# Order of steps in the first maxima, and value visits, of a five-layer-pair transformer kernel

### Which function is being tuned?

```python
x = attn_tok(x)                      # 512 image tokens, no mask, qkv bias, output bias, layer norm
h = concat(x, txt)                   # 512 + 32 = 544 tokens
h += attn_a0(ln(h)); h += hash_ffn(ln(h))          # causal, with a position bias from cosines and sines
h += attn_a1(ln(h)); h  = ffn_1(...)               # causal, polynomial weights in place of a softmax
h += attn_w2(ln(h)); h  = top1_ffn(attn_a2(...))   # w2: 16 heads of 64, soft mask; a2: no mask, biases
h += attn_a3(ln(h)); out = h + moe(ln(h))          # a3: causal, gated values

def attn(x, Wqkv, Wo):               # for each head
    q, k, v = split(x @ Wqkv + b)
    s = q @ k.T * scale              # masked in the causal layers
    p = exp(s - max(s)); return ((p @ v) / sum(p)) @ Wo + bo
```

### Which lines change?

Seven edits. (1) The value sums of a key block, which come in up to two parts, stay one visit only where the attention is causal and not wide (a0, a1, a3); elsewhere each part is a visit of its own. (2) The `bias` step stands among the steps of the first maxima, not in group 1. (3) The second dense half also stands there, in tok, a2 and a3. (4) Fillers stand only at the reuse of banks of a first dense half, 3 each. (5) GpSimd sets the ones rows of the keys first, and then zeroes the values; a semaphore of its own tells of the values. (6) In tok the output weights are loaded with the first inputs, ahead of the rows; they were in the later prefetch. (7) The bias step waits for those weights alone.

```diff
 
 
-def attention_order(wide, poly, bias, heads, nch, nqch, parts, in_prob, in_smax, tail_queries, folded):
+def attention_order(wide, poly, bias, heads, nch, nqch, parts, in_prob, in_smax, tail_queries, folded, joined):
 
 
...
         first = ahead(0)
         two = 2 * len(stacks(0, 0))
-        rest = [("value", t, 0) for t in range(2, nch)]
+        rest = [("value", t, 0) for t in range(2, nch)] + ([("bias",)] if folded else [])
+        second_half = [("dense", side, 1) for side in sides]
         steps += [("value", t, 0) for t in range(2)] + first[:two]
-        steps += mixed(first[two:], rest)
+        steps += mixed(first[two:], rest + ([] if poly or bias else second_half))
         deferred = [] if poly else [("mrow", 0, 2)]
         waiting, due, since, to_norm, to_mask = [], [], 0, [], []
...
 
             others = ahead(g + 1) if g + 1 < groups else []
-            if g == 0:
-                others[6:6] = [("dense", side, 1) for side in sides]
+            if g == 0 and (poly or bias):
+                others[6:6] = second_half
             main = mixed(probs, others)
             for s in main:
...
                     steps += deferred
                     deferred = [] if poly else [("mrow", g + 1, 2)]
-                if g == 1 and t == 1 and h == 0 and folded:
-                    steps.append(("bias",))
                 since += 1
                 if waiting and not poly and since >= 2 and (t < nch - 1 or g + 1 == groups or nqch > 4 and not poly):
...
                 if h + in_prob[t] == heads:
                     to_mask = [("mask", g, t)] if poly else []
-                    waiting.append([s for part in range(parts[t]) for s in sums(g, t, part)])
+                    visits = [sums(g, t, part) for part in range(parts[t])]
+                    waiting += [[s for each in visits for s in each]] if joined else visits
                     since = 0
         steps += to_mask
...
         in_prob[tail_keys] = heads
     steps = attention_order(wide, poly, bias, heads, nch, nqch, [len(q_pieces(t)) for t in range(nch)],
-                            in_prob, in_smax, tail_queries, bv_out is not None)
+                            in_prob, in_smax, tail_queries, bv_out is not None, hard)
 
     def rows_of(t, h=None):
...
         values_read, values_ready, gate_ready = sem("values_read"), sem("values_ready"), sem("gate_ready")
         maxes_taken = sem("maxes_taken")
+        values_zeroed = sem("values_zeroed") if not wide else None
         prefix_ready = sem("prefix_ready") if poly else None
         tails_zeroed, q_tails_ready, k_tails_ready = (sem(k) for k in ("tails_zeroed", "q_tails_ready", "k_tails_ready")) \
...
 
                     for earlier in place[use][3]:
-                        if no < first_av and not bias and kind_of[earlier][0] == "dense":
+                        if no < first_av and not bias and kind_of[earlier][0] == "dense" and nth[earlier] == 1:
                             if x_ready and x_ready.banks and not idled:
                                 pe.wait_ge(*x_ready.banks)
                             idled = True
-                            keep_busy(pe, env, RING, 6 if nth[earlier] == KC else 3)
+                            keep_busy(pe, env, RING, 3)
                         pe.wait_ge(last_reader[kind_of[earlier]], nth[earlier])
                 if kind == "bias":
-                    if prefetch:
-                        pe.wait_ge(prefetched, 16 * len(prefetch))
+                    wait_for(pe, "out_weights")
                     for mc in range(KC):
                         for part in range(groups):
...
                     act.wait_ge(*ready(use))
                     if not wide:
-                        act.wait_ge(set_up, 1)
+                        act.wait_ge(values_zeroed, 1)
                     per = BANK // HD2 if wide else NH
                     act.activation(value[rows, t, w * per:w * per + per, 0:hd],
...
                 if poly:
                     chain(pool.memset(halves[:, :], 0.5))
-                chain(pool.memset(value[:, :, :, :], 0.0))
-                chain(pool.memset(value[:, :, :, HD:HD + 1], 1.0))
                 pool.memset(maxes[:, :, :], 0.0).then_inc(set_up, 1)
                 pool.wait_ge(set_up, 1)
-            for tail in tail_buffers:
-                pool.memset(tail[:, :, :, :].bitcast(F32), 0.0).then_inc(tails_zeroed, 1)
-            if spread is not None:
-                every_head = c16("ident")[:, P - TAIL:P].unsqueeze(1).to_broadcast([P, heads, TAIL])
-                pool.tensor_copy(spread[:, :, :], every_head).then_inc(tails_zeroed, 1)
-            if tails_set:
-                pool.wait_ge(tails_zeroed, tails_set)
             for i in range(2):
                 if bias:
...
                 elif not wide and not poly and i == 0:
                     pool.memset(kst[i][MAX_ROW:MAX_ROW + MAX_PARTS, :, :].bitcast(F32), 1.0).then_inc(set_up, 1)
-                else:
-                    continue
-                pool.wait_ge(set_up, i + 2)
+                if bias or not wide and not poly and i == 0:
+                    pool.wait_ge(set_up, i + 2)
+                if not wide and i == 0:
+                    chain(pool.memset(value[:, :, :, :], 0.0))
+                    chain(pool.memset(value[:, :, :, HD:HD + 1], 1.0))
+                    pool.sem_inc(values_zeroed, 1)
+                    for tail in tail_buffers:
+                        pool.memset(tail[:, :, :, :].bitcast(F32), 0.0).then_inc(tails_zeroed, 1)
+                    if spread is not None:
+                        every_head = c16("ident")[:, P - TAIL:P].unsqueeze(1).to_broadcast([P, heads, TAIL])
+                        pool.tensor_copy(spread[:, :, :], every_head).then_inc(tails_zeroed, 1)
+                    if tails_set:
+                        pool.wait_ge(tails_zeroed, tails_set)
 
             for g in range(1, groups if paired else 0):
...
                     src = ps[rows, place[use][0], 0:NH * hd].rearrange("p (h d) -> p h d", h=NH)
                     dst = value[rows, t, :, 0:hd]
+                    if t == 0:
+                        dve.wait_ge(values_zeroed, 1)
                     bias_row = row(bv)[rows, :].rearrange("p (h d) -> p h d", h=NH)
                     if gate:
...
 
         late = [(consts[:, first_consts:], a["consts"][:, first_consts:]), (ab[:, :], a["alpha_beta"]),
-                (h[:, :, S_IMG:T], a["txt"]), weights("tok")[1]]
+                (h[:, :, S_IMG:T], a["txt"])]
         late_tables = [(stacks[k][:, :, :, :], a[f"stack_{k}"]) for k in STACKS if k != "p"]
 
...
             loads = [("x", h[:, :, 0:S_IMG], a["x"]), ("keys_queries", w[:, :, 0:2 * D], w_in[:, :, 0:2 * D]),
                      ("vectors", vectors[:, :], a["vectors"]), ("consts16", consts16[:, :], a["consts16"]),
-                     ("values", w[:, :, 2 * D:3 * D], w_in[:, :, 2 * D:3 * D]), ("rows", rows[:, :], a["rows"]),
-                     ("consts", consts[:, 0:first_consts], a["consts"][:, 0:first_consts])]
+                     ("values", w[:, :, 2 * D:3 * D], w_in[:, :, 2 * D:3 * D]), ("consts", consts[:, 0:first_consts], a["consts"][:, 0:first_consts]),
+                     ("out_weights", *weights("tok")[1]), ("rows", rows[:, :], a["rows"])]
             arriving = {what: sem(f"arrived_{what}") for what, _, _ in loads}
             arriving["picks"] = stacks_loaded
```

### What does the profiler show before the change?

How to read it: one execution, slowest core, us unless ns; L and a number is a source line. 1 busy time by engine, 2 the same in 40 slices (tenths; PEclk the granted TensorE clock), 3 DMA queues, 4 the chain that set the end, 5 groups by cost and what they waited for, 6 DMA issues and landing times. The chain is left out here.

```text
span 1261.0 us, 18081 instructions; the slowest of 8 cores (1244.7 to 1261.0 us)
## 1 busy us (share of the span) xinstructions
PE 1167.6 (93%) x7244; PEld 844.7 (67%) x7244; DVE 528.6 (42%) x1053; ACT 541.2 (43%) x993; POOL 232.2 (18%) x246
## 2 busy tenths in 40 slices
PE   6998999898898998999999998999999999899998
PEld 3545777677656565566666666666678997566887
DVE  4752444124542232455445235553323113652654
ACT  3673555422573453444444433455323333444432
POOL 3301100000320000044444622200001220420000
PEclk9999999999898998999999997998999999987999
DMA  6300000230101005000000012000023800002342
GB/s 188 93 1 13 30 2 1 86 99 2 41 2 56 7 20 152 1 1 1 1 1 1 1 31 103 1 1 1 1 106 111 321 34 1 1 1 78 108 150 76
DMA packets 24182, 60.56 MB, mean 48 GB/s; under 512 B 5768, under 2 KB 15520, under 8 KB 21028
## 3 DMA queue, kind: packets, MB, share of 16 engines
q1 hardware_dynamic: 19844, 37.30, 9.1%
q0 software_dynamic: 4256, 22.11, 5.1%
HBM read 68.05 MB, written 0.28 MB: 54 GB/s over the span
## 5 line engine op out<-in xcount | busy, mean ns | idle before, releaser
L1369 DVE TENSOR_REDUCE a_maxes<-banks 128x1 f32<-128x544 f32 (+4 forms) x148 | 96.0, 676 | 74.3 <-PE banks L784 31.1
L1152 ACT ACTIVATE a_prob<-banks 128x544 f32<-128x544 f32 (+5 forms) x168 | 85.4, 524 | 93.6 <-PE banks L784 55.0
L1003 PE MATMUL banks<-a_qst,a_kst 98*128 98x272 f32 (+14 forms) x400 | 101.1, 343 | 9.4 <-ACT a_qst L1176 4.5
L1003 PEld LDWEIGHTS banks<-a_qst,a_kst 98*128 98x128 f32 (+2 forms) x400 | 66.8, 207 | 44.2 <-issue 24.7
L1152 ACT ACTIVATE w_prob<-banks 128x544 f32<-128x544 f32 (+1 forms) x80 | 49.7, 621 | 79.0 <-PE banks L784 78.0
L1257 POOL TENSOR_TENSOR w_ksum<-w_ksum,w_prob 128x544 f32<-128x544 f32 (+1 forms) x48 | 64.4, 1341 | 44.8 <-ACT w_prob L1152 42.0
L1369 DVE TENSOR_REDUCE w_maxes<-banks 128x1 f32<-128x544 f32 (+1 forms) x80 | 55.2, 722 | 40.9 <-PE banks L955 40.4
L1262 POOL TENSOR_TENSOR a_o<-a_osum,a_inv 128x544 f32<-128x544 f32 (+1 forms) x16 | 19.2, 1201 | 275.3 <-ACT a_inv L1187 275.3
L1030 PE MATMUL banks<-a_prob,a_value 128*32 128x272 f32 (+10 forms) x928 | 67.1, 390 | 2.6 <-DVE a_prob L1394 2.3
L955 PE MATMUL banks<-a_kst,a_qst 96*128 96x272 f32 (+3 forms) x224 | 66.0, 380 | 3.7 <-POOL a_kst L1224 1.0
L784 PE MATMUL banks<-consts 128*128 128x128 bf16 (+4 forms) x352 | 64.0, 228 | 0.0
(11 more groups left out here) (405 smaller groups left out, 2611.5 us busy)
## 6 DMA issues: line engine op xcount, KB each, us to landing
f_w_sb<-in_f_w SPq DMA_DIRECT2D x8, 1024.0 KB, 6.9
f_w<-in_f_w SPq DMA_DIRECT2D x16, 256.0 KB, 9.0
m_w2b<-in_f_w SPq DMA_DIRECT2D x8, 512.0 KB, 4.7
w_qkv_sb<-in_w_qkv SPq DMA_DIRECT2D x2, 1536.0 KB, 14.2
wqkv<-in_a_qkv SPq DMA_DIRECT2D x3, 768.0 KB, 4.8
wo<-in_a_o SPq DMA_DIRECT2D x4, 512.0 KB, 5.7
f_rw_sb<-in_f_rw SPq DMA_DIRECT2D x2, 1024.0 KB, 10.7
f_sw_sb<-in_f_sw SPq DMA_DIRECT2D x3, 512.0 KB, 4.9
```

Source lines behind the costliest of these rows:

```text
L1003: mm = pe.matmul(ps[:, bank, at:at + v - u], kst2[g % k_bufs][0:k, stack_of(h), a:a + P], qst2[g % 2][0:k, h, u:v], start=not wide and h = ...
L1152: act.activation(dst, src, func, **args)\
L1369: dve.tensor_reduce(maxes[lo:P, t, h:h + k], src, op=ALU.max, axis=axis)\
```

### What were the times without the change?

| what | value |
|---|---|
| time, median of 3 runs | 1262.44 us (1260.65 to 1279.84) |
| the profiled execution | 1262.88 us; span of its slowest core 1261.0 us |
| spans of the 8 cores | 1244.7 to 1261.0 us |
| granted TensorE clock, mean of a core | 0.955 to 0.967 |
| TensorE (PE) busy | 1167.6 us (93%), 7244 matmuls |
| TensorE weight loads (PEld) busy | 844.7 us (67%) |
| VectorE (DVE), ScalarE (ACT), GpSimd (POOL) busy | 42%, 43%, 18% |
| constant matmuls of `keep_busy` (L140) | 239, 62.3 us |

### What did the forecast say?

TensorE, busy 93% of the span, was taken to bound the kernel. The gains summed to 6.5 us, a third was given back, and 4.5 us off 1262.4 gave 1258 us, range 1251 to 1265 (8 times in 10).

### Did it help?

The changed kernel takes 1248.14 us (median of 4 runs) against 1263.43 us before, beside it. One execution of each kernel (1308.37 and 1279.84 us) was in a slower state, which the ratio leaves out; three of the experiments' profiles show a clock of 0.81 on two or four cores between 129 and 291 us, outside every stretch that the experiments compare. The profiled execution took 1246.96 us.

The account below looks back on a forecast made before the run.

Parts of the forecast that it names:

- the sum: Total of the forecast gains over a3, a2 and tok, 6.5 us, before a third was given back.
- the third: Share of the 6.5 us given back for a lower granted TensorE clock, leaving 4.5 us.
- the clock term: Whole kernel: TensorE with fewer gaps gets a lower clock, so a third of the 6.5 us gain is given back.
- the value visits at 0.5 us: Separate value visits change only a2, as tok has one part a visit, and give perhaps 0.5 us.
- The bias step's TensorE work stays: Moving the bias step to the first maxima leaves its TensorE work as it was; no gain counted.
- the second dense half: Moved into the first maxima, it fills TensorE's waits: 2.5 us for a3, 2 us for a2, 0.5 us for tok.
- the ones rows and the fillers: Ones rows first removes a2's wait of 0.96 us for them; the fillers dropped save nothing.
- tok: The attention where the second dense half, moved into the first maxima, was to gain 0.5 us.

### Why was the prediction wrong?

It forecast 1258 us, and the kernel took 1248.1. The direction was right. The gain was more than three times the forecast one, and the main reason is the clock.

**The main cause** is the splitting of a2's value visits, through TensorE's clock. a2's value sums now come mostly in bursts of eight matmuls (as the trace counts them) with scores between them, in place of sixteen in a row. That edit alone, made to the kernel before, shortened the stretch of a2's copies (from ScalarE's first to its last copy of a group's value sums out of PSUM) from 73.3 to 66.8 us (mean of 8 cores). The clock loss of that stretch, its length times one minus the granted clock, fell from 8.3 to 1.9 us. With the way to that stretch from the attention before, a2 fell by 7.0 us. Joining the visits again in the changed kernel took 7.2 us back. That is about half of the 13.7 us by which the mean span of the cores fell. With all edits the stretch takes 63.1 us and loses 0.2. Over the whole kernel the clock loss fell from 48.9 to 34.5 us a core. By stages, a2 gained 12.0 us where the sum had 3.5 (before the third was given back), a3 3.1 where it had 2.5, tok lost about 1, and the rest lost 0.3.

**Step that failed, first: the sign of the clock term.** The prediction gave a third of its gain back, "because a TensorE with fewer gaps is granted a lower clock", and leaned on a row with TensorE busy 9.63 of 10 us at a clock of 0.66. That row was read backwards. The clock fell (core 6 of the kernel before) after 5 us with TensorE busy only 3.14, and in the 10.2 us at half clock that followed it was busy 9.91, with matmuls that take longer at that clock: on core 0 sixteen value sums in a row took 2.04 us at half clock and 1.12 at full. With 24 score matmuls added to the same stretch of the kernel before, the loss fell from 8.3 to 4.9 us, and the stretch from 73.3 to 71.0. This agrees with the Trainium skill, "TensorE: Matmul & The Clock Gate", Part 1: the throttled clock is the default, "and activity releases the throttle". But the trace does not show it everywhere: in the program's first 10 us (core 6 before) TensorE was busy 1.30 us and the granted clock read 1.00. The sign is not the whole miss: with nothing given back the forecast would have been 1255.9 us, still 7.8 above the measured time.

**Step that failed, second: the value visits at 0.5 us.** This is the step that missed most of the size. No row stood behind the 0.5. TensorE's waits are short there (none over 0.6 us in the stretch before), and the sum left out that the same matmuls in another order can run at another clock. In the stretch of copies they measured 6.5 us alone, and 4.8 us when they were joined again in the changed kernel (7.0 and 7.2 us with the way to it).

**Step that failed, third: the bias step priced at nothing ("The bias step's TensorE work stays").** Its 16 matmuls of one column each are 1.9 us of work and moved from a2's copies to its first maxima. Put back there in the changed kernel it cost the copies 5.2 us, while their clock loss grew by 4.1, and saved 3.1 us ahead of them. Net, moving it out gained 2.1 us in a2, which the sum had at nothing. In tok, moving it with its weights gained nothing.

**Right in kind: the second dense half.** The forecast was 2.5 us in a3, from filled waits. Between a2's last and a3's first copy it measured 3.6 us alone and 3.4 us when put back, with 2.4 and 2.9 us of clock loss in them. So the gain has a clock part that the forecast did not have. TensorE's waits on the tail copy and on the query rows fell from 6.2 to 3.6 us. In a2 the forecast was 2 us: its way to the first copy and its copies came to 149.7 us with the half put back and 149.4 us with the change, and to 160.9 with the half moved alone against 161.4 before, so there it gave 0.3 to 0.5 us.

**Right in the trace: the ones rows and the fillers.** The wait of 0.96 us for the ones rows is gone, though no run shows what that was worth, and the count of filler matmuls is 239 in both kernels.

**tok** was forecast to gain 0.5 us and lost about 1: its first copy comes 3.4 us later, and its copies take 2.4 us less. The clock loss ahead of that copy grew by 2.8 us (0.2 to 3.0). With the bias step and the load of the output weights put back where they were, the copy came at 52.0 us (2.1); with the second half alone moved it came at 51.8 (2.1). The output weights, loaded with the first inputs, go with a later stacking table: its load took 8.5 us from issue to landing (core 4) against 6.5 (core 6 before), and TensorE waited 0.8 us for it where there had been no wait. That this wait is the weights' doing was not tested alone.

**What stays open** is what exactly lets the clock fall. TensorE's busy share does not tell it (93% at 0.88, 94% at 1.00), nor do its waits. The order of the matmuls is not all of it either: in a3's copies of the kernel before, the same order lost 0.0 us on two cores (32.4 us) and 10.1 us on five (40.7 us). In a2 the splitting, the bias step and the second half account for 9.4 to 9.9 of the 12.0 us; the rest is one of the edits that no run took alone (the order of ones rows and zeroing) or comes of the edits together. And the parts don't add up by edits: with visits joined in the changed kernel the copies took 67.9 us and not 73.3 less the bias step's 1.9, so the edits lean on each other through the clock.

### What carries over to other kernels?

Before pricing a reordering by waits, work out the clock loss of each stretch, its length times one minus the granted clock, and ask which loss the new order will change; where it is 49 us in all and the waits are tenths of a microsecond, the clock can be the larger prize. It is an upper bound: ahead of a2's copies 6.4 us less of it went with a stretch only 1.8 us shorter. Do not read a stretch that is nearly full at a low clock as proof that a full TensorE is slowed: here it was a consequence of the lower clock. Where a burst of value sums or of one-column matmuls stands in the order is then worth a run of its own, read by marks of each stage on all cores.

### What did the runs show of the hardware?

- The granted clock differed between two orders of the same matmuls whose busy shares were 93% and 94%: 0.88 (core 6 before) against 1.00 (core 4 after). It was no chance of one core: the stretch took 72.5 to 76.8 us on the cores of before, and 62.9 us on seven of after and 64.5 on the eighth. The Trainium skill's opening page, "Trainium Kernel Development and Optimization", section "Performance Expectations", says that matmul busy time is a bad measure of how near a kernel is to roofline. The trace agrees: TensorE was busy 9.91 of 10.20 us at a clock of 0.50.
- Work added made a stretch shorter: 24 matmuls more and 2.3 us less.
- 16 matmuls of one column each (a2's bias step, 1.9 us of work) were followed by a fall of the clock, during them or within 1.7 us, on 63 of 64 cores in eight profiles. Put back into a2's copies in the changed kernel they went with 4.1 us of clock loss there. It was not so everywhere: the same step in tok went with a fall on 31 of 64 cores.
